# Keeping the outputs of two graph-attention layers in SBUF between the layers

### Which function is being tuned?

```python
def _gat_layer(x, W, attn_l, attn_r, bias, src, dst, num_heads, head_dim, use_elu):
    z = (x @ W).reshape(N, num_heads, head_dim)
    el = jnp.sum(z * attn_l, axis=-1)
    er = jnp.sum(z * attn_r, axis=-1)
    e = jax.nn.leaky_relu(el[src] + er[dst], NEG_SLOPE)
    m = jax.ops.segment_max(e, dst, num_segments=N)
    ex = jnp.exp(e - m[dst])
    denom = jax.ops.segment_sum(ex, dst, num_segments=N)
    alpha = ex / denom[dst]
    msg = alpha[:, :, None] * z[src]
    out = jax.ops.segment_sum(msg, dst, num_segments=N)
    out = out + z
    out = out + bias.reshape(1, num_heads, head_dim)
    if use_elu:
        out = jax.nn.elu(out)
    return out.reshape(N, num_heads * head_dim)
x = _gat_layer(node_features, W0, al0, ar0, b0, src, dst, 12, 64, True)
x = _gat_layer(x, W1, al1, ar1, b1, src, dst, 12, 64, True)
x = _gat_layer(x, W2, al2, ar2, b2, src, dst, 1, 768, False)
```

### What does the change do?

The result of a twelve-head layer is no longer stored to DRAM and loaded again. `finish` writes the quotient of a half head to `og` and signals `out_done` at once; the second half's `finish` then adds both halves of `og` into the head's columns of `z`, in place. The next layer (`inner` is the layer whose `z` it reads) builds its input tile from `z` plus the bias, in the same VectorE instruction that added the bias before; that instruction now waits for `x_free` itself. SyncE neither waits for stores nor loads input tiles for `g1` and `g2`, and GpSimd stores nothing for `g0` and `g1`. The bias vector gets a place behind `z`; `g2` sets its column of ones after the loop of its projection. The two halves' denominators get places of their own.

```diff
         self.totals = dict(
-            w_in=[16] * 2, v_in=self.vectors, scored=T, x_in=[16 * HT * (not spill)] * 2, ...
+            w_in=[16] * 2, v_in=self.vectors, scored=T, x_in=[16 * HT * (not spill and self.inner is None)] * 2, ...
...
-                L.xbias = carve(at, P, L.K)
+                L.xbias = carve(Z_AT + T * 12 * 65 if L.inner is not None else at, P, L.K)
...
         def gat_sync(e, L):
             if not L.spill:
                 load_vectors(e, L)
+            if not L.spill and L.inner is None:
                 with e.Fori(0, HT) as i:
...
             load_projection(e, following, 1)
-            previous_stored(e, L)
+            if following.inner is None:
+                previous_stored(e, L)
             gat_sync(e, following)
...
-                    if L.batched:
-                        e.wait_ge(L.out_done, L.since["out_done"] + 2 + 2 * h + half + 1)
-                        e.dma_start(by_tile(L.dst)[:, half * HT:(half + 1) * HT, bass.ds(h * 64, 64)],
-                                    L.og[half][:, 0:HT * 64].rearrange("p (t f) -> p t f", t=HT)).then_inc(L.stored[half], 16)
-                        continue
...
-            if L.H > 1:
+            if L.spill:
                 with e.Fori(0, L.H) as h:
                     store(h)
...
             e.wait_ge(L.v_in, L.since["v_in"] + L.vectors)
-            if not L.spill:
+            if L.batched or L.inner is None and not L.spill:
                 e.memset(L.z_ones, 1.0).then_inc(L.ones, 1)
...
+                x = L.xin[u]
+                if L.inner is not None:
+                    e.wait_ge(L.x_free, L.since["x_free"] + t + 1)
+                    by_head = lambda a: a.rearrange("p (h d) -> p h d", d=64)
+                    st.add(e.tensor_tensor(by_head(x), L.inner.z[:, t, :, 0:64], by_head(L.xbias), ALU.add))
+                    st.wait()
+                    e.tensor_scalar(L.low[u], x, 0.0, None, ALU.min).then_inc(L.half_prep, 1)
+                    e.wait_ge(L.mid, L.since["mid"] + t + 1)
+                    e.scalar_tensor_tensor(out=x, in0=L.low[u], scalar=-1.0, in1=x, op0=ALU.add, op1=ALU.max).then_inc(L.prepped, 1)
+                    return
                 e.wait_ge(L.x_in[u], L.since["x_in"][u] + 16 * (i + 1))
-                x = L.xin[u]
...
             if not L.batched:
+                if L.inner is not None:
+                    e.memset(L.z_ones, 1.0).then_inc(L.ones, 1)
                 max_part(0, range(T))
...
-                    e.wait_ge(L.stored[half], L.since["stored"][half] + 16 * h)
-                    st.add(e.tensor_tensor(o, sums[:, :, 0:64], rd.rearrange("p (t o) -> p t o", o=1).to_broadcast([P, HT, 64]), ALU.mult))
-                    st.wait()
-                    e.tensor_tensor(o, o, L.z[:, half * HT:(half + 1) * HT, h, 0:64], ALU.add).then_inc(L.out_done, 1)
+                    e.tensor_tensor(o, sums[:, :, 0:64], rd.rearrange("p (t o) -> p t o", o=1).to_broadcast([P, HT, 64]),
+                                    ALU.mult).then_inc(L.out_done, 1)
+                    if half == 0:
+                        return
+                    e.wait_ge(L.out_done, L.since["out_done"] + 2 + 2 * h + 2)
+                    for part in range(2):
+                        zh = L.z[:, part * HT:(part + 1) * HT, h, 0:64]
+                        st.add(e.tensor_tensor(zh, L.og[part][:, 0:HT * 64].rearrange("p (t f) -> p t f", t=HT), zh, ALU.add))
                     return
```

More of the change, by code:

```diff
@@ L89, in __init__ @@
     def __init__(self, name, heads, width, k_tiles, prep, spill, add_z, signals, before):
+        self.inner = before if before is not None and before.batched else None
         self.name, self.H, self.D, self.KT = name, heads, width, k_tiles
@@ L115, in __init__ @@
         self.totals = dict(
-            w_in=[16] * 2, v_in=self.vectors, scored=T, x_in=[16 * HT * (not spill)] * 2, x_free=T, half_prep=T, mid=T, prepped=T, tp_ready=G * T, xt_ready=G * T,
+            w_in=[16] * 2, v_in=self.vectors, scored=T, x_in=[16 * HT * (not spill and self.inner is None)] * 2, x_free=T, half_prep=T, mid=T, prepped=T, tp_ready=G * T, xt_ready=G * T,
             zp_ready=NC * T, z_ready=NC * T, ones=1, spilled=[16 * HT * spill] * 2, elt_ready=3 * told, elt_sb=3 * told, scaled=1, el_out=16 * told,
@@ L122, in __init__ @@
             er_in=[16 * n * self.batched for n in of], r2_in=[48 * heads * self.batched] * 2, z_in=[16 * n * spill for n in of_dma], e_ready=2 * T * heads, leaned=2 * T * heads * (not self.batched),
-            p_ready=2 * T * heads, p_free=2 * heads, ag_ready=banks, out_done=banks, stored=[8 * banks * (heads > 1)] * 2)
+            p_ready=2 * T * heads, p_free=2 * heads, ag_ready=banks, out_done=banks, stored=[8 * banks * (heads > 1 and not self.batched)] * 2)
         self.since = {k: [0, 0] if isinstance(v, list) else 0 for k, v in self.totals.items()}
@@ L272, in graph_transformer @@
         z_heads = dram("z_heads", (4, N, 512))
-        raw = [dram(f"raw{i}", (N, C)) for i in range(2)] + [None, dram("raw3", (N, 2048)), None]
+        raw3 = dram("raw3", (N, 2048))
         x2 = dram("x2", (N, C))
@@ L340, in graph_transformer @@
                                (A["L1_gnn_W2"], A["L1_gnn_a2_src"], A["L1_gnn_a2_dst"])][n]
-            L.src = [A["x"], raw[0], raw[1], x2, raw[3]][n]
+            L.src = [A["x"], None, None, None, raw3][n]
             L.src_bias = [None, A["L0_gnn_b0"], A["L0_gnn_b1"], None, A["L1_gnn_b1"]][n]
-            L.dst = raw[n]
+            L.dst = raw3
             L.w_sb = carve(P_AT, 128, L.KT * L.F).rearrange("p (k f) -> p k f", k=L.KT)
@@ L1685, in weights @@
                                        in1=counts, op0=ALU.min, op1=ALU.mult).then_inc(L.p_ready, 1)
-            rd = small[0:P, 110:110 + HT]
+            rds = [small[0:P, 110 + half * HT:110 + (half + 1) * HT] for half in range(2)]
             def finish(h, half, tiles=range(HT)):
+                rd = rds[half if L.batched else 0]
                 if L.batched:
```

### Where does the old version spend its time?

One profiled execution on the slowest core, in us unless ns is written; L12 is line 12 of the kernel. 1 busy time (PEld: TensorE's weight loads), 2 busy tenths in 40 slices (PEclk: granted clock), 3 DMA queues, 4 the chain that ended last, 5 costly groups with the idle time before them and its releaser, 6 DMA issues.

```text
span 3494.5 us, 45857 instructions
## 1 busy us (share of the span) xinstructions
PE 2914.8 (83%) x14613; PEld 2141.8 (61%) x14614; DVE 1911.9 (55%) x3661; ACT 1137.0 (33%) x1827; POOL 212.1 (6%) x237
## 2 busy tenths in 40 slices
PE   6875799996849999966978849979996898896984
PEld 4543688885438888833656624458885555465762
DVE  7755899983579999536541124476640334532113
ACT  1121688873237877612103301121110211211110
POOL 0000000000000000100001120000000000000112
PEclk9988899998969999988988979979998999897995
DMA  1011121112012111110124642112213110023434
GB/s 66 0 36 47 45 69 54 56 49 62 31 58 60 55 57 62 47 49 25 44 72 153 197 147 83 48 70 73 82 37 126 46 47 17 33 76 113 167 135 137
DMA packets 90489, 246.94 MB, mean 71 GB/s; under 512 B 19129, under 2 KB 31875, under 8 KB 87497
## 3 DMA queue, kind: packets, MB, share of 16 engines
q1 hardware_dynamic: 60761, 174.51, 13.9%
q0 software_dynamic: 23216, 55.62, 6.4%
q10 hardware_dynamic: 6400, 15.36, 1.3%
HBM read 185.28 MB, written 62.62 MB: 71 GB/s over the span
## 4 chain that ended last, share of the span: by engine, by line
PE 38%; DVE 6%; DMA 5%; issue 2%; ACT 1%; SPq 0%; POOL 0%; ACTq 0%; DVEq 0%; POOLq 0%
PE psum L1000 17%; PE psum L919 10%; PE psum L1125 4%; PE psum L1134 4%; DMA arena<-y_rows,arena 1%; DVE arena L1552 1%; DMA y_rows<-arena 1%; DMA arena<-xn_rows,arena 1%; PE psum L1073 1%; DVE arena L1851 1%; DMA arena<-raw 1%; DVE arena L1670 1%; PE psum L1107 1%; PE psum L1112 1%; PE psum L909 0%
## 5 line engine op out<-in xcount | busy, mean ns | idle before, releaser
L919 PE MATMUL psum<-arena 128*125 128x384 f32 (+1 forms) x1840 | 666.7, 522 | 7.3 <-ACT arena L1237 7.3
L1000 PE MATMUL psum<-arena 125*125 125x256 f32 (+3 forms) x2400 | 631.4, 423 | 46.0 <-DVE arena L1684 46.0
L1030 PEld LDWEIGHTS psum<-arena 125*125 125x125 f32 x4800 | 578.8, 190 | 70.2 <-DVE arena L1681 15.8
L1000 PEld LDWEIGHTS psum<-arena 125*125 125x125 f32 x2400 | 450.7, 190 | 215.6 <-DVE arena L1684 39.9
L1030 PE MATMUL psum<-arena 125*125 (+1 forms) x4800 | 566.8, 271 | 15.5 <-DVE arena L1681 15.5
L919 PEld LDWEIGHTS psum<-arena 128*125 128x125 f32 x1840 | 347.1, 191 | 300.5 <-issue 118.6
L1020 PE MATMUL psum<-arena,spread 126*125 126x313 f32 (+1 forms) x1344 | 438.3, 450 | 31.7 <-DMA arena<-r_rows 18.7
L1681 DVE SCALAR_TENSOR_TENSOR arena<-arena,edge_counts 125x625 f32<-125x625 f32 x480 | 381.3, 804 | 75.9 <-ACT arena L1322 75.8
L1614 DVE CUSTOM_DVE_ANT_0 arena<-arena,no_edge_bias 125x1250 bf16<-125x1250 f32 x270 | 392.5, 1454 | 43.4 <-DMA arena<-el_rows 40.6
L1309 ACT ACTIVATE arena<-arena,el 125x625 f32<-125x625 f32 x480 | 386.4, 806 | 38.3 <-DMA arena<-el_rows 38.3
L1322 ACT ACTIVATE arena<-psum,el 125x625 f32<-125x625 f32 x336 | 262.4, 781 | 198.9 <-PE psum L1020 175.8
(11 more groups left out here) (209 smaller groups left out, 2454.8 us busy)
## 6 DMA issues: line engine op xcount, KB each, us to landing
arena<-el_rows SPq DMA_DIRECT2D x51, 610.4 KB
arena<-in_L_ffn_W SPq DMA_DIRECT2D x16, 1152.0 KB, 8.8
y_rows<-arena SPq DMA_DIRECT2D x47, 384.0 KB, 2.4
arena<-r_rows SPq DMA_DIRECT2D x24, 610.4 KB
arena<-in_L_w SPq DMA_DIRECT2D x16, 768.0 KB, 6.3
arena<-in_L_gnn_W SPq DMA_DIRECT2D x4, 3072.0 KB, 14.7
raw<-arena POOLq DMA_DIRECT2D x40, 250.0 KB, 2.8
arena<-raw SPq DMA_DIRECT2D x10, 1000.0 KB
```

The lines of the kernel that those rows point to most:

```text
L919: ins = e.matmul(bank[0:P, 0:w], L.xt[u][:, k, :], L.w_sb[:, k, at:at + w], start=(k == 0), stop=(k == L.KT - 1))
L1000: ins = e.matmul(banks[2 + 2 * (j % 2) + c][0:P, 0:w], Ph[half][:, s, d * P:(d + 1) * P], (L.zh[u] if L.spill else L.z)[:, s, at:at + w], ...
L1030: ins = e.matmul(banks[2 + half][0:P, d * 65:(d + 1) * 65], Ph[half][:, s, d * P:(d + 1) * P], L.z[:, s, h, :], start=(s == 0), stop=(s == ...
```

### How fast was the old version?

| | us |
|---|---|
| median of three runs | 3494.69 |
| lowest, highest of the three | 3488.45, 3496.25 |
| the profiled execution's own time | 3496.23 |
| span of the profiled execution, first to last instruction | 3494.5 |
| TensorE busy (83% of the span) | 2914.8 |
| VectorE busy (55%) | 1911.9 |
| ScalarE busy (33%) | 1137.0 |
| GpSimd busy (6%) | 212.1 |
| mean granted TensorE clock, share of full speed | 0.911 |

### Faster or slower?

New time over old: 0.982, so faster.

The changed kernel takes 3428.91 us (median of four runs, 3426.71 to 3436.54) against 3494.23 for the kernel before (now of four runs too): a ratio of 0.982, with an interval of 0.98 to 0.9839. The forecast was 3428 us. The profiled execution took 3426.71 us, its span 3425.0 against 3494.5, a difference of 69.5 us.

What follows compares the result with a forecast made beforehand. Bounds: store and vector waits at two boundaries, the input-load ring in the projection loops, TensorE in the heads. Gains 17.9 + 17.5 + 14.9 + 13.1 + 3 = 66.4 us off 3494.7 give about 3428 us, range 3411 to 3448.

Steps and rivals of the forecast that it cites:

- Step 1, the boundaries: Between g0, g1 and g2: stores, their wait and tile loads go, vectors queue behind weights; gains 17.9 and 17.5 us.
- The rival of vectors hidden wholly: At both boundaries: vectors in by 829.6, 8.6 us more gain, 3420 us; chance 0.17 together with heads relieved.
- Step 2, the loops: Projection loops of g1 and g2: without the load, TensorE becomes the bound at 8.5 us a step; gains 14.9 and 13.1 us.
- The ring: Projection loops: matmul frees the input buffer, the load starts, VectorE waits 3.04 us, then TensorE transposes; 10.62 us a tile.
- the sign of the ring: Loops: transposes over 9 us apart, VectorE's line 1541 releasing, would show the rival of handoffs setting pace, 3456 us; chance 0.12.
- By a hair: Projection loops: TensorE becomes the bound narrowly, VectorE's chain taking 8.3 us against TensorE's 8.5 us.
- The 0.8 + 0.1 us behind the loop: Behind g2's projection loop: 0.8 us lost as maxima wait for tile 7's copy, about 0.1 us for the moved memset.
- Step 3, the heads: Heads of twelve-head layers: 0.15 us for each of 20 heads, 3 us; the stores' going gives nothing more outside the boundaries.
- VectorE's saved waits: Heads: per head VectorE saves one 0.17 us wait between product and sum, and a semaphore wait.
- VectorE 35.77 us of 37.62: Heads: VectorE's busy time, close behind TensorE's 37.62 of 37.62 us; TensorE was taken as the bound.
- the rival of a slower kernel: Projections: denser work draws the lower clock, 15.4 us a projection instead of 7.8, 3580 us in all; chance 0.04.
- The sum: Whole kernel: 17.9 + 17.5 + 14.9 + 13.1 + 3 = 66.4 us gained, giving about 3428 us.

Runs made afterwards that it cites:

- e1: Changed kernel with SyncE issuing the next layer's three vectors before it waits for the weights' place; 3417.78 us, ratio 0.977.
- e6: Changed kernel with the 48 stores put back and SyncE waiting for the last stores to land before issuing the vectors; 3464.11 us, ratio 0.9906.
- e2: Changed kernel with the input tiles' loads and VectorE's wait for them put back, loaded values unused; 3460.55 us, ratio 0.9905.
- e4: Changed kernel with VectorE making each input tile one step earlier in g1's loop, tile t+3 ahead of score(t); 3422.75 us, ratio 0.9786.
- second profile of before: The kernel before, unchanged, run and profiled once more; 3488.87 us, ratio 0.9997.
- e7: Changed kernel with the 48 stores put back, but in runs of 1280 bytes per partition instead of five of 256; 3426.66 us, ratio 0.9801.
- e8: Kernel before with stores in 1280-byte runs and g1, g2 loading node features; heads 415.21 and 413.54 us (total 3466.59 us not read).
- e3: Changed kernel with GpSimd's 48 stores put back into an unread scratch tensor, with VectorE's wait for them; 3438.77 us, ratio 0.9834.
- e5: Changed kernel with both orders: vectors issued ahead of the weights, and g1's tile t+3 made ahead of scores t; 3417.85 us, ratio 0.9767.
- e9: The kernel of e5, both orders together, run once more; 3413.66 us, ratio 0.9773.

### Why was the prediction right, and where its steps were off?

**Step 1, the boundaries: right in cause and size.** The forecast had the first tile 6.3 and 6.2 us behind the start of the last `finish` (833.9 - 827.58, 1482.9 - 1476.68); it came 6.80 and 6.38 us behind it. The forecast let the vectors flow alone at 125 kB per us behind weights of 8 us; the trace shows 126 GB/s, and the vectors in 17.9 and 17.4 us after the weights' issue where 17.2 were forecast. E1 removes that wait, e6 brings the old one back. The rival of vectors hidden wholly falls by the 4.96 and 4.53 us, and is what e1 builds.

**Step 2, the loops: right in cause, off in two sizes that cancel in part (-2.3 and +0.9 us).** The ring was the load (e2). In `g1` the step is 8.82 us, not 8.5: VectorE's chain was put at 8.3 us by adding up copy, scores and tile, without what passes between them. The trace has 0.27 us between the scores and the next tile, 0.65 where the register loop turns, 0.08 more in the tile and 0.14 to the transposes, so the chain is 8.8 to 9.2 us, and at four of seven tiles TensorE waits. Two of those steps take 9.2 and 9.4 us with VectorE's last step as the releaser, which the forecast had set as the sign of the ring; but no load stands behind it, and e4 ends it by VectorE's order alone. "By a hair" was the step that failed: 8.3 against 8.5 was no margin for what the sum left out, and e4 shows that this order alone costs 3.05 us (61.75 - 58.70). In `g2`, whose scores are shorter for VectorE, TensorE is the bound, and a step is 8.38 us: the 0.70 us from transposes to first matmul holds only after a wait, back to back it is 0.64. The 0.8 + 0.1 us behind the loop measured 0.86. Against the second profile of before, the two loops gain 10.8 and 13.5 us instead of 12.6 and 14.9.

**Step 3, the heads: near in size, wrong in cause.** 3 us were forecast, 4.5 came in this pair of profiles, 5.0 from the second profile of before, without the first half heads. The forecast had put them down to VectorE's saved waits, and had said that the stores' going gives nothing more. The failing term is that one: the stores delayed the row vectors, and through them TensorE, 1.5 to 3.0 us a layer (e7, e8); the saved waits give nothing that shows. Of a wait of VectorE's for a store no trace of these heads has any idle time, and the wait between product and sum came to 1.9 us in all of `g0`'s heads before, on an engine that wasn't the bound. The evidence was in the earlier trace rows, which the forecast used for a bound only. "VectorE 35.77 us of 37.62" never became a bound.

The Trainium skill (DMA: Bandwidth & Descriptors, "Specifications") gives 512 bytes as the least transfer for full rate, and its section "Queues, rings and completion order" has each DMA engine take turns between the queues it serves, a packet at a time. The stores' runs were 256 bytes. The forecast drew on that page for the vectors and not for these; e3 and e7 agree with it, with 6.6 against 2.3 us to land and 10.4 against 2.4 and 3.7 us of waits for the other queue's rows. Which of the two is at work no run here tells apart.

**The clock: right.** It stood at 1.00 in both loops, as in the windows above; the rival of a slower kernel didn't come.

**The sum.** 17.4 + 17.35 + 12.6 + 14.9 - 0.9 + 4.5 = 65.9 us against 66.4 forecast. Another 1.1 us come from the first two tiles, which the forecast had left at nothing; the rest of that row (0.6) and the other rows of the table (-1.2, -3.4 and 6.4) are within what the repeats of both kernels show as chance. That the loops' missing 1.4 us and the heads' 1.5 too many cancel is luck, and with the second profile of before the same rows give 63.0 us instead of 65.9. That the median met 3428 within 1 us is luck beyond this: the changed kernel's three medians lie between 3423.87 and 3428.91.

### What carries over to other kernels?

Ask of a removed store three separate things: who waits for it, what its queue holds up, and how many pieces it moves in; a store that nobody waits for can still delay another queue's loads. When a wait goes, the next one in the chain is usually already in the trace: look for a place where the same queue carries the same order. Where two engines' chains come within a few per cent, count the gaps between instructions of one engine, or put the work that feeds the bound first, as e4 does.

### What did the runs show that was not expected?

The first half head of a twelve-head layer takes anything from 17.1 to 25.4 us in unchanged code, by where TensorE's clock comes back to its 2.4 GHz level after the idle stretches ahead of it. Windows over the first half heads of `g0` and `g1`, both kernels with the same code (e5, then e9):

```profile
416.92:440.69 23.77, 23.77 (x129) 20.78 (x129) 17.61 (x27) 14.63 (x20) 0.00 (x0) 0.75 0.01 2
1034.80:1051.94 17.14, 17.14 (x121) 15.04 (x121) 17.07 (x27) 14.18 (x20) 0.00 (x0) 1.00 0.00 1
```

```profile
417.15:434.31 17.16, 17.16 (x121) 15.06 (x121) 17.09 (x28) 13.89 (x20) 0.00 (x0) 1.00 0.01 2
1022.11:1040.92 18.81, 18.81 (x131) 16.71 (x130) 17.46 (x27) 14.64 (x20) 0.00 (x0) 0.97 0.00 1
```

At a granted clock of 1.00 it takes 17.1 us, at 0.75 23.8, with TensorE busy throughout. The windows hold 121 to 131 matmuls, so a part of the difference, about 1 us, isn't the clock's. In `g1` the stretch ahead of it varies too (113 to 119 us), and where that took 117 to 119 us (e1, e4, e5, e7, e8) the half head took only 17.1 to 17.6. In this kernel that is up to 8 us a layer of chance, as much as either order of e1 or e4 is worth, and a reason to compare such changes by their stretches and by repeats rather than by one median.
